# Expert rows stored by token and choice, the gated input made in one step, and a new order of the work

## The edit

Four things change together. The scatter that builds the table of slots now writes, for each slot, a number that tells token and choice; VectorE makes two tables of it. The store of a tile's rows is no longer a plain DMA by ScalarE's queue but an indirect DMA by GpSimd, which puts each row at its token and choice. The 32 indirect picks of GpSimd become 8 plain loads of SyncE's queue. ScalarE no longer turns the tanh into the sigmoid (tanh + 1) / 2; VectorE computes (tanh + 1) * conv in one instruction, where GpSimd multiplied before for 14 of the 16 sequences, and the missing half is taken into the root (a scale of -0.25 in the logarithm). Last, the calls on all engines but SyncE's loads stand in a new order, over most turns.

```diff
-        ys_rows = nc.dram_tensor("ys_rows", (NT * P, D), F32, kind="Internal").ap()
+        choice_rows = nc.dram_tensor("choice_rows", (NASG + P, D), F32, kind="Internal").ap()
...
+            def picking(f, b):                                    # SyncE
+                sp.wait_ge(y_stored, 16 * NT * (f + 1))
+                for k in range(TOPK):
+                    rows = choice_rows[k * NTOK + b * T:k * NTOK + (b + 1) * T]
+                    sp.dma_start(picked[:, b * TC:(b + 1) * TC, k, :], rows.rearrange("(c p) d -> p c d", p=P))\
+                        .then_inc(picks[b], 16)
...
-            def gated_input(p):                                   # GpSimd
-                s = rec_sets[set_of(p)]
-                pool.wait_ge(gates_out.sem, gates_out.count(p, "w"))
-                pool.wait_ge(conv.sem, conv.count(p, "c01"))
-                pool.tensor_tensor(s.ig[:], s.ig[:], s.cv[:], ALU.mult).then_inc(gin.sem, 1)
...
-            def picking(f, b):                                    # GpSimd
-                pool.wait_ge(y_stored, 16 * NT * (f + 1))
-                for c in range(TC * b, TC * (b + 1)):
-                    for k in range(TOPK):
-                        n = k * NCH + c
-                        pool.indirect_dma_start(
-                            out=picked[:, c, k, :], out_offset=None, in_=ys_rows,
-                            in_offset=bass.IndirectOffsetOnAxis(ap=slot_i[:, n:n + 1], axis=0)).then_inc(picks[c], 16)
+            def scatter_rows(n):
+                t = tile_of(n)
+                if n == NT:
+                    for b in range(NB):
+                        pool.wait_ge(picks[b], 16 * TOPK)
+                pool.wait_ge(y_out, n + 1)
+                pool.indirect_dma_start(out=choice_rows, out_offset=bass.IndirectOffsetOnAxis(ap=choice_of_slot[:, t:t + 1], axis=0),
+                                        in_=ys[:], in_offset=None).then_inc(y_stored, 16)
...
-                act.wait_ge(gates_out.sem, gates_out.count(p, "i1"))
-                nc.scalar.activation(s.ig[:], s.ig[:], ACT.Identity, bias=half[:], scale=0.5).then_inc(gates_out.sem, 1)
...
-                nc.scalar.activation(s.om[:], s.om[:], ACT.Ln, scale=-1.0).then_inc(root.sem, 1)
+                nc.scalar.activation(s.om[:], s.om[:], ACT.Ln, scale=-0.25).then_inc(root.sem, 1)
...
             def rows_back(n):
-                t = tile_of(n)
                 act.wait_ge(tiles_done, n + 1)
                 if n:
                     act.wait_ge(y_stored, 16 * n)
                 nc.scalar.activation(ys[:], bank_e[:, 0:D], ACT.Copy).then_inc(y_out, 1)
-                act.wait_ge(y_out, n + 1)
-                act.dma_start(ys_rows[t * P:(t + 1) * P, :], ys[:]).then_inc(y_stored, 16)
...
+            def slot_tables():                                    # VectorE
+                dve.wait_ge(table_loaded, 16)
+                nc.vector.tensor_scalar(token_of_slot[:], choice_of_slot[:], float(-NTOK), float(-NTOK), ALU.is_ge, ALU.mult)\
+                    .then_inc(slots_known.sem, 1)
+                dve.wait_ge(slots_known.sem, slots_known.count(0, "second"))
+                nc.vector.tensor_scalar(choice_of_slot[:], choice_of_slot[:], float(NASG), None, ALU.add)\
+                    .then_inc(slots_known.sem, 1)
+                dve.wait_ge(slots_known.sem, slots_known.count(0, "choice"))
+                nc.vector.scalar_tensor_tensor(token_of_slot[:], choice_of_slot[:], float(NASG - 1), token_of_slot[:],
+                                               ALU.min, ALU.add).then_inc(slots_known.sem, 1)
...
             def gated_input(p):
                 s = rec_sets[set_of(p)]
-                dve.wait_ge(gates_out.sem, gates_out.count(p, "w"))
+                dve.wait_ge(gates_out.sem, gates_out.count(p, "i1"))
                 dve.wait_ge(conv.sem, conv.count(p, "c01"))
-                nc.vector.tensor_tensor(s.ig[:], s.ig[:], s.cv[:], ALU.mult).then_inc(gin.sem, 1)
+                nc.vector.scalar_tensor_tensor(s.ig[:], s.ig[:], 1.0, s.cv[:], ALU.add, ALU.mult).then_inc(gin.sem, 1)
...
                 finish(14)                                        # VectorE, the end of turn 16
                 taps(15)
                 split_taps(15)
+                residual(14)
+                scales(15)
                 gated_input(15)
-                scales(15)
                 scaled_input(15)
                 recur(15)
                 merge(1, 0)
-                residual(14)
                 mean_square(15)
```

More of the change, by code:

```diff
@@ L266, in hybrid_kernel @@
         slot_i = sb("slot_i", [P, NCH * TOPK], I32)
-        token_id = sb("token_id", [P, NCH], I32)
-        token_of_slot = sb("token_of_slot", [P, NT], I32)
+        choice_id = sb("choice_id", [P, TOPK * NCH], I32)
+        choice_of_slot, token_of_slot = (sb(f"{name}_of_slot", [P, NT], I32) for name in ("choice", "token"))
         table = sb("table", [1, NUSE], I32)
@@ L413, in hybrid_kernel @@
         y_stored = sem("y_stored")
-        picks = [sem(f"picks{c}") for c in range(NCH)]
+        slots_known = steps("slots_known", ["second", "choice", "token"], 1)
+        picks = [sem(f"picks{b}") for b in range(NB)]
         biased = steps("biased", numbered("b", NCH), 2)
@@ L623, in turn_8 @@
                 load_second(19)
+                picking(0, 0)
                 store(4)
@@ L969, in turn_4, with turn_5 @@
+                norm2(4)
                 scaled_input(0)
-                norm2(4)
-                next_gather(4, "c")
                 keep1(5)
+                scatter_rows(5)
                 norm3(1)
                 mean_power(0)
+                scatter_rows(6)
+            def turn_5():
+                norm1(6)
                 residual(0)
-            def turn_5():
+                next_gather(4, "d")
+                scatter_rows(7)
                 next_gather(5, "a")
-                keep3(1)
[L980 to L986, removed]
+                norm2(5)
+                scatter_rows(8)
+                next_gather(5, "b")
+                keep2(5)
+                scaled_input(1)
+                scatter_rows(9)
+                keep3(1)
+                mean_power(1)
+                norm3(2)
@@ L987, in turn_5, with turn_6 @@
                 keep1(6)
-                norm3(2)
-                mean_power(1)
+            def turn_6():
                 next_gather(5, "c")
-            def turn_6():
+                norm1(7)
+                scatter_rows(10)
+                residual(1)
+                next_gather(6, "a")
+                next_gather(6, "c")
+                scatter_rows(11)
                 keep3(2)
[L994 to L997, removed]
@@ L1012, in turn_7 @@
-                keep3(3)
+                scatter_rows(14)
+                next_gather(7, "c")
                 next_gather(7, "b")
-                next_gather(7, "c")
-                keep2(7)
                 norm2(7)
                 scaled_input(3)
-                mean_power(3)
+                keep2(7)
+                keep3(3)
+                scatter_rows(15)
+                keep1(8)
                 next_gather(8, "a")
                 norm3(4)
+                keep3(4)
+                mean_power(3)
@@ L1035, in turn_9 @@
                 mean_power(4)
-                picking(0, 0)
+                scatter_rows(19)
                 norm1(10)
+                residual(4)
                 norm3(5)
-                residual(4)
-                picking(0, 1)
                 keep2(9)
                 norm2(9)
-                gated_input(5)
                 keep1(10)
@@ L1061, in turn_11, with turn_12 @@
                 norm_power(1)
-                gated_input(7)
+                keep1(11)
+                gather(NT)
                 scaled_input(7)
-                gather(NT)
-                keep1(11)
+                gather(NT + 1)
+                norm1(12)
                 mean_power(7)
-                norm1(12)
+                residual(7)
+                next_gather(11, "b")
                 norm3(8)
-                keep3(8)
[L1070 to L1079, removed]
+                scatter_rows(20)
+                norm2(11)
+                norm3(9)
+                next_gather(11, "c")
+                scatter_rows(21)
+                keep2(11)
+                scaled_input(8)
+            def turn_12():
+                keep3(9)
+                keep3(8)
+                keep1(12)
                 mean_power(8)
+                next_gather(11, "d")
+                next_gather(12, "b")
                 residual(8)
-            def turn_12():
-                keep1(12)
-                next_gather(12, "b")
+                scatter_rows(22)
                 norm1(13)
-                keep3(9)
-                next_gather(11, "d")
-                gated_input(9)
                 norm3(10)
+                scatter_rows(23)
+                norm2(12)
                 scaled_input(9)
                 keep2(12)
-                norm2(12)
```

(155 more changed lines are left out.)

1448 lines of the change are left out of this document (722 added, 726 removed).

## What the kernel has to compute

```python
x = x + attn_a(_layernorm(x))   # RWKV: time mix (three products, recurrence, output product), channel mix with FF = 1024
x = x + ffn(_layernorm(x))      # experts, see below
x = x + attn_b(_layernorm(x))   # gated recurrence, see below
x = x + ffn(_layernorm(x))

def attn_b(x):
    x_conv = causal_depthwise_conv(x, conv_w, conv_b)
    r_t = sigmoid(x_conv @ W_r.T + b_r)
    i_t = sigmoid(x_conv @ W_i.T + b_i)
    a_t = sigmoid(log_a) ** (8.0 * r_t)
    inp = i_t * x_conv
    scale = sqrt(clip(1.0 - a_t * a_t, 0.0))
    # h = a_t * h + scale * inp, step by step in time
    out = hs @ W_out.T
    return out * rsqrt(mean(out * out) + 1e-6) * gamma

def ffn(x):                      # weights and indices are given for the first 1024 rows
    order = argsort(expert_indices.reshape(-1))
    tok = order // 2             # 8 experts, 2 choices for each token
    h = gelu(ragged_dot(x[tok], w1, tokens_per_expert))
    ys = ragged_dot(h, w2, tokens_per_expert) * weights[order]
    return zeros.at[tok].add(ys) + bias
```

## The kernel as it stood

| | before |
|---|---|
| median of 3 runs | 1268.12 us (1268.06 to 1269.3) |
| the profiled execution's own time | 1264.64 us |
| its span | 1262.7 us |
| PE (TensorE matmul) busy | 1190.1 us, 94% |
| VectorE (DVE) busy | 879.3 us, 70% |
| ScalarE (ACT) busy | 718.8 us, 57% |
| GpSimd (POOL) busy | 582.8 us, 46% |
| granted TensorE clock, mean | 0.982 of full speed |

### Its profile

The page is one execution under the profiler, slowest core; times in us unless marked ns, Lnnn a source line. Parts: engine busy times, 40 slices in busy tenths (PEclk is TensorE's granted clock), DMA queues, the critical chain, the costliest instruction groups (busy, mean ns, idle before and its releaser), DMA issues. The chain is left out here.

```text
span 1262.7 us, 17104 instructions
## 1 busy us (share of the span) xinstructions
PE 1190.1 (94%) x5812; PEld 930.9 (74%) x5812; DVE 879.3 (70%) x1494; ACT 718.8 (57%) x1116; POOL 582.8 (46%) x529
## 2 busy tenths in 40 slices
PE   5699999999999999999998989999999999999982
PEld 2487787886877868778776768778778688688871
DVE  7998976668466656775988987687666757555335
ACT  2455463563745646456566768667677474573633
POOL 4326653437144261255575728458463716224015
PEclk9799999999999999999998999999999999999996
DMA  7012154557466346666231115774645654736534
GB/s 209 17 35 50 18 176 120 164 143 210 156 189 179 106 126 184 195 179 179 68 84 17 34 27 171 194 192 126 175 131 157 197 162 136 220 104 202 153 91 134
DMA packets 113031, 170.79 MB, mean 135 GB/s; under 512 B 10025, under 2 KB 86577, under 8 KB 112945
## 3 DMA queue, kind: packets, MB, share of 16 engines
q1 hardware_dynamic: 94864, 124.59, 30.9%
q0 software_dynamic: 12320, 39.86, 15.8%
q10 hardware_dynamic: 5760, 5.25, 1.2%
HBM read 138.20 MB, written 16.27 MB: 122 GB/s over the span
## 5 line engine op out<-in xcount | busy, mean ns | idle before, releaser
L2272 PE MATMUL psum<-fwv,hid 128*128 128x256 f32 x1024 | 239.2, 380 | 2.0 <-ACT hid L1247 2.0
L2272 PEld LDWEIGHTS psum<-fwv,hid 128*128 128x128 f32 x1024 | 189.9, 190 | 31.9 <-ACT hid L1247 3.9
L788 POOL TENSOR_TENSOR rstd<-varis,half_neg 128x4 f32<-128x4 f32 x64 | 94.0, 1468 | 161.2 <-DVE varis L3193 109.4
L2313 PEld LDWEIGHTS psum<-xst,ew 128*128 128x128 f32 x1024 | 123.6, 192 | 8.0 <-issue 3.3
L2313 PE MATMUL psum<-xst,ew 128*128 128x128 f32 x1024 | 125.0, 275 | 0.8 <-ACT xst L1330 0.6
L905 POOL DMA_INDIRECT xs<-xf_rows,token_of_slot x40 | 52.6, 1316 | 142.6 <-PE psum L2301 122.1
L2321 PE MATMUL psum<-ew,hidt 128*128 128x256 f32 x512 | 115.9, 379 | 2.5 <-DMA ew<-in_w 1.8
L1243 ACT ACTIVATE hid<-psum 128x512 f32<-128x512 f32 x128 | 75.3, 595 | 63.4 <-PE psum L2193 43.2
L792 POOL TENSOR_SCALAR xhat<-rows_ring,negmean,rstd 128x256 f32<-128x256 f32 x108 | 103.6, 969 | 15.7 <-PE psum L2182 9.5
L2321 PEld LDWEIGHTS psum<-ew,hidt 128*128 128x128 f32 x512 | 96.8, 190 | 18.0 <-ACT hidt L1343 2.9
L1343 ACT ACTIVATE hidt<-psum 128x512 f32<-128x512 f32 x80 | 47.8, 598 | 93.4 <-PE psum L2313 79.8
(11 more groups left out here) (307 smaller groups left out, 2552.1 us busy)
## 6 DMA issues: line engine op xcount, KB each, us to landing
ew<-in_w SPq DMA_DIRECT2D x64, 1024.0 KB, 5.7
ew<-in_w SPq DMA_DIRECT2D x64, 512.0 KB, 4.7
rows_ring<-bias_rows POOLq DMA_DIRECT2D x28, 512.0 KB, 5.8
rows_ring<-in_x SPq DMA_DIRECT2D x14, 512.0 KB, 6.7
rows_ring<-y POOLq DMA_DIRECT2D x14, 512.0 KB, 5.2
out<-rows_ring SPq DMA_DIRECT2D x14, 512.0 KB, 6.4
rows_ring<-space POOLq DMA_DIRECT2D x12, 512.0 KB, 6.2
ys_rows<-ys ACTq DMA_DIRECT2D x40, 128.0 KB, 4.2
```

Of the source, the lines that this page charges most:

```text
L788: pool.tensor_tensor(dst, src, half_neg[:, 0:src.shape[1]], ALU.pow).then_inc(done, 1)
L2272: last = nc.tensor.matmul(rows4[:, k, :], hid[:, j % NHID, k * P:(k + 1) * P], fwv[:, j, :], start=j == 0 and k % 2 == 0, stop=j == FC - 1 ...
L2313: last = nc.tensor.matmul(bank_e[:, j * P:(j + 1) * P], ew1[:, c, at:at + P], xst[:, c, :], start=c == 0, stop=c == DC - 1)
```

## On the chip

New time over old: 0.9955, so close to no change.

| | before | after |
|---|---|---|
| median | 1266.74 us (14 runs, 1263.2 to 1270.31) | 1260.76 us (14 runs, 1256.26 to 1266.23) |
| ratio | | 0.9955, 95% interval 0.9937 to 0.9972 |
| the profiled execution's own time | 1264.64 us | 1256.26 us |
| its span | 1262.7 us | 1254.5 us |
| TensorE busy | 1190.1 us | 1185.8 us |

The change makes the kernel 0.45% faster, 5.7 us by the ratio; the two medians lie 6.0 us apart. The spans of the two profiled executions differ by 8.2 us, more than the medians do: the one of after was the fastest of its 14. The traces therefore say where time went, and the ratios how much.

The account below looks back on a forecast made before the run. The prediction took TensorE to bound the kernel and summed 1.15 (end) + 3 (middle) + 1 (start) = 5.1 us, so 1268.1 - 5.1 = 1263.0 us; range 1254 to 1270 us, chance of faster 0.60.

Parts of the forecast that it names:

- That TensorE bounds it: Whole kernel: TensorE is busy for 94% of the span, and the change takes no product away.
- That gains can come only from its waits: Whole kernel: a gain can come only from TensorE's 72.6 us of idle time, where the change shortens what ends it.
- ScalarE's and GpSimd's savings: Elsewhere: GpSimd loses 35.0 us of multiplying and 32 picks, ScalarE 18 us; TensorE fills these stages, nothing should show.
- 1.15 us at the end: Behind the last gated recurrence: without ScalarE's step from tanh to sigmoid the last scan and all behind it come 1.15 us earlier.
- The faster picks: At the very end: they gain nothing, as the last merge follows the last residual directly.
- 3 us in the middle: Four loads for 16 indirect picks, 2.5 us multiplications gone from GpSimd and the new order may give back 3 us.
- 1.2 us per sequence against: In the middle: VectorE, the fullest engine after TensorE there, gets about 1.2 us more for each of two sequences.
- 1 us at the start: At the start of the kernel: the new order may give 1 us.
- The way to the other side: PSUM copies wait for scatters behind GpSimd's normalising; a quarter of 40 tiles at 0.8 us loses 8 us, giving 1271 us.

## Looking back

### Why the prediction was right on the total, and where its steps missed

The forecast was 1263 us, 5.1 us faster; measured were 5.7 us (ratio 0.9955, 0.9937 to 0.9972). **The main cause, as far as the runs show it, is the gated input made in one step on VectorE, from the tanh: it is enough for the whole gain.** The kernel before with that part alone, all other calls in their old order and this one in a good place, took 1261.8 us beside 1267.5 us, ratio 0.9949 (0.9932 to 0.9966). The new order with the old operations was not run.

That the total came so near was in part luck. In the profiled executions the middle gave 8.4 us where 3 us were forecast; against that stand 1.0 us more waiting at the start where 1 us was to be gained, and a wait of 3.07 us for one tile.

**That TensorE bounds it: right. That gains can come only from its waits: half right.** Between 640 and 800 us its idle time fell from 11.6 to 6.4 us. But over the whole span idle time fell by 3.9 us (72.6 to 68.7 us) and busy time by 4.3 us (1190.1 to 1185.8 us), with the same matmuls, because the clock was at half for less time. Apart from the places below, ScalarE's and GpSimd's savings (19 and 39 us of busy time) show nowhere, as forecast.

**1.15 us at the end, from ScalarE's sigmoid step: right.** From the last tanh to the last products 12.3 us became 11.0 us. The faster picks gave nothing there, as forecast.

**3 us in the middle, from four plain loads for 16 picks, a lighter GpSimd and the new order: the step that failed.** The term was too small, 8.4 us in the profiled executions (5.2 us of idle time and 3.2 us of clock), and its reasons were mostly wrong:

- The picks: with the rows by token and choice alone TensorE's wait near 680 us was 3.28 us as before, and the kernel took 1265.0 us beside 1266.1 us, ratio 0.9986 (0.9972 to 1.0).
- The new order: it was not needed. Both parts in the old order, with one call well placed, gave 0.9958 (0.9942 to 0.9973), the change's own ratio. Only a mixture costs: the changed kernel with two of its turns (630 to 760 us) put back into the old order took 1267.4 us, ratio 1.0007 (0.9993 to 1.0021), though the wait near 680 us was gone there too.
- The sigmoid step was priced at the end alone, and the work moved from GpSimd to VectorE as 1.2 us per sequence against. In the middle the moved work fell into VectorE's idle time, and the dropped step let VectorE gain 0.2 us on GpSimd's next multiplication. Before, a VectorE instruction with two inputs from SBUF started just behind that one and took 2.85 us instead of 0.75 us; in the kernel with the gated input alone it is ahead and takes 0.74 us. The scan came 2.7 us sooner, and TensorE's wait of 3.28 us became 0.57 us. The Trainium skill, page "SBUF — State Buffer", section "SBUF: two separate sides", says that VectorE with two SBUF inputs and GpSimd reading SBUF lock one another out for a whole instruction, whichever starts first. The traces agree: 2.85 us beside a GpSimd instruction that had just begun, 0.74 us where VectorE was first, and GpSimd's then took 2.75 us instead of 2.34 us. That this collision is the reason was read from the traces: of seven kernels with the old order in the middle two have both it and the wait, and five have neither; no run moved it by itself. In the changed kernel that VectorE instruction stands behind the scan, so there the order keeps the two apart as well.
- The clock: the fall to half speed for 6.8 us behind that wait was seen as 0.96 and not priced. Where the wait shrank to 0.6 us the clock stayed whole. After a wait of 3 us it may fall or not: behind the same wait at 213 us it was 1.00 in one kernel's profile and 0.66 in another's.

**1 us at the start, from the new order: wrong.** The first output products start 1.3 us later (45.16 for 43.86 us), 1.0 us of it by longer waits that end with VectorE: a scan came 0.63 us later, and 0.8 us of small instructions for the table of slots now stand ahead of the last step.

**The way to the other side, scatters in GpSimd's queue that hold tiles up: it exists, once.** It was priced at 8 us for ten tiles. One tile in 40 was held for 3.07 us. Its rows had stood ready for 18.6 us before GpSimd issued the scatter, behind a call that waited 9.28 us for VectorE and others. In the old order the same scatters hold no tile, so this is a matter of the call's place.

Where the gain could have been lost altogether was not foreseen: a call that waits in VectorE's program order. With both parts in the old order and the input of sequence 13 one place too early, VectorE waited 5.31 us for a gate, TensorE 4.61 us for what stood behind it, and the clock fell to 0.66 over ten microseconds. The ratio was 1.0003 (0.9991 to 1.0014); moving that one call made it 0.9958.

What stays open: what the new order would give with the old operations, and whether it brings anything over the old one with that call moved (0.9955 and 0.9958 can't be told apart). Its losses of 0.5 to 1.0 us of waiting at the start and 3.07 us at 213 us are absent in the old order, and the wait for expert weights near 480 us, 0.69 to 4.33 us in the old order, is absent in the new one. A kernel that keeps the better of each was not tried.

### What to carry to other kernels

Before a VectorE instruction is moved or added in a kernel near its bound, look at which GpSimd instruction runs beside it: here a shift of 0.2 us decided over 2 us for an instruction with two inputs, and 3.2 us more where TensorE's clock fell behind the wait.

A new call in the program order of an engine is to be placed by its latest input in each repetition, not by a pattern: in 13 of 14 sequences "behind the scaling" was followed by no wait of TensorE above 1.2 us for the recurrence, and in the fourteenth it cost the whole gain. The same holds for the scatter at 205 us, which stood behind a call with a later input.

When a change of operations comes with a new order, run the operations in the old order and look at the waits, not only at the time: here the time said "order" and the trace said "one call".

### What the runs showed of the hardware

- A VectorE `scalar_tensor_tensor` of 128x512 f32 takes 0.74 us, and 2.85 us where GpSimd's multiplication of 128x1024 f32 began just ahead of it (2.34 us); VectorE's ended some 0.5 us after GpSimd's. Where VectorE's began 0.2 us ahead it took 0.74 us, and GpSimd's 2.75 us.
- TensorE's granted clock after a wait of about 3 us is not fixed: 1.00 and 0.66 over the ten microseconds about the same wait (3.07 and 3.04 us) in two kernels; after 4.61 us it was 0.66, after 4.92 us 0.83, after waits of 0.6 us it stayed at 1.00. Near 2 us it differs too: over the ten microseconds from 730 us, behind the same wait of 1.93 and 1.95 us, it was 1.00 in one kernel and 0.83 in another. The times of one kernel go with it roughly: the fastest runs of after (1256.26 and 1257.11 us) have mean clocks of 0.986 and 0.984, the slowest (1265.04 and 1266.23 us) 0.980 and 0.981; the lowest, 0.978, belongs to one of 1262.54 us.
- An indirect scatter of 128 rows of 1 KB let go of its source 8.0 us after its start on GpSimd (205.04 to 213.06 us, one instance), where the plain store before took a median of 4.2 us from issue to landing. GpSimd had issued an accumulating load of 512 KB 1.3 us ahead of it (203.76 us); how much of the 8.0 us is the scatter's own the trace doesn't tell.
